# Projections by pairs, first stacks loaded from ScalarE's queue, values projected last, six maxima of the next pair moved ahead

**Profile.** The page is one execution under the profiler, slowest core; times in us unless marked ns, Lnnn a source line. Parts: engine busy times, 40 slices in busy tenths (PEclk is TensorE's granted clock), DMA queues, the critical chain, the costliest instruction groups (busy, mean ns, idle before and its releaser), DMA issues.

```text
span 840.8 us, 12763 instructions
## 1 busy us (share of the span) xinstructions
PE 748.8 (89%) x3844; PEld 389.3 (46%) x3877; DVE 459.4 (55%) x963; ACT 311.2 (37%) x478; POOL 181.2 (22%) x204
## 2 busy tenths in 40 slices
PE   5977699999899999888897799999999999999992
PEld 2633143433333334254442256656555666666551
DVE  2637698998898883352475433155212333333266
ACT  1522046656556656632354433221112222222131
POOL 5423021222122132221011100003761000000472
PEclk9989599999999999999999899999999999999997
DMA  9473735246245202214011149401221222222243
GB/s 269 159 172 94 177 57 118 53 85 120 53 84 119 50 13 46 48 44 151 3 27 30 24 142 349 135 1 38 100 76 44 88 87 87 87 87 76 81 126 113
DMA packets 79440, 78.03 MB, mean 93 GB/s; under 512 B 33486, under 2 KB 71195, under 8 KB 77851
## 3 DMA queue, kind: packets, MB, share of 16 engines
q1 hardware_dynamic: 69676, 60.75, 27.4%
q10 hardware_dynamic: 6648, 8.34, 3.3%
q0 software_dynamic: 3072, 8.39, 3.1%
HBM read 47.05 MB, written 25.03 MB: 86 GB/s over the span
## 4 chain that ended last, share of the span: by engine, by line
PE 65%; DVE 14%; issue 8%; POOL 4%; DMA 4%; ACT 3%; SPq 1%; DVEq 0%; another core or an unknown queue 0%; ACTq 0%; POOLq 0%
PE PS L1224 10%; PE PS L1297 10%; DVE tops L1429 7%; PE PS L977 6%; PE PS L1233 5%; PE PS L1316 5%; PE PS L964 5%; PE PS L918 5%; PE PS L1091 4%; POOL region_r L678 3%; PE PS L936 3%; PE PS L1121 2%; PE PS L1105 2%; PE PS L1062 2%; PE PS L1131 1%
## 5 line engine op out<-in xcount | busy, mean ns | idle before, releaser
L1429 DVE TENSOR_REDUCE tops<-PS 128x1 f32<-128x512 f32 (+3 forms) x304 | 180.7, 650 | 26.2 <-PE PS L922 14.1
L745 ACT ACTIVATE region_r<-PS 128x1024 f32<-128x1024 f32 (+2 forms) x192 | 145.1, 809 | 102.8 <-PE PS L964 102.5
L918 PE MATMUL PS<-region_r 96*128 96x128 bf16 (+3 forms) x576 | 111.5, 285 | 13.9 <-DVE tops L1429 12.2
L1224 PE MATMUL PS<-feat_b,region_s 128*128 128x512 f32 x256 | 118.0, 607 | 0.5 <-DVE region_m L1819 0.5
L964 PE MATMUL PS<-region_r 128*128 128x512 bf16 (+3 forms) x374 | 87.2, 328 | 9.6 <-DMA region_r<-region_r 4.5
L918 PEld LDWEIGHTS PS<-region_r 96*128 96x128 bf16 x576 | 44.8, 100 | 97.4 <-DVE tops L1429 78.6
L1297 PE MATMUL PS<-region_r,region_m 128*128 x188 | 88.7, 594 | 0.4 <-ACT region_m L858 0.4
L977 PE MATMUL PS<-region_r 128*32 128x512 f32 (+3 forms) x768 | 82.3, 503 | 7.2 <-DVE region_s L1505 6.3
L613 POOL TENSOR_SCALAR_AFFINE_SELECT region_r<-region_r 128x512 f32<-128x512 f32 x64 | 40.8, 637 | 179.3 <-ACT region_r L745 179.3
L1224 PEld LDWEIGHTS PS<-feat_b,region_s 128*128 128x128 f32 x256 | 49.5, 195 | 51.9 <-issue 49.8
L1759 DVE TENSOR_TENSOR region_w<-region_m,PS 128x512 f32<-128x512 f32 x32 | 22.0, 687 | 85.9 <-PE PS L1224 72.7
(11 more groups left out here) (143 smaller groups left out, 871.4 us busy)
## 6 DMA issues: line engine op xcount, KB each, us to landing
region_r<-in_rw_dram SPq DMA_DIRECT2D x12, 1024.0 KB, 12.1
slots_x_d<-ntop SPq DMA_DIRECT2D x8, 768.0 KB, 4.5
region_m<-slots_x_d SPq DMA_DIRECT2D x47, 128.0 KB, 2.0
slots_y_d<-region_m SPq DMA_DIRECT2D x47, 128.0 KB, 1.7
q_parts_d<-region_m SPq DMA_DIRECT2D x8, 384.0 KB, 2.5
k_parts_d<-region_m SPq DMA_DIRECT2D x8, 384.0 KB, 2.6
region_r<-q_parts_d SPq DMA_DIRECT2D x8, 384.0 KB, 5.0
region_r<-k_parts_d SPq DMA_DIRECT2D x8, 384.0 KB, 7.4
```

The source lines that it names most:

```text
L745: act.activation(probs[:, st % A.slots, 2 * hp:2 * hp + 2, q0:CH], PS[:, 2 + 2 * hp:4 + 2 * hp, q0:CH], ACT.Exp, scale=SCALE).then_inc(s.e ...
L918: mm = pe.matmul(bank[:, a * w:(a + 1) * w], q_st[0:STACK, p, h0 + a, i * P:(i + 1) * P], k_st[0:STACK, p, h0 + a, k0:k0 + w], start=(a == ...
L1224: mm = pe.matmul(PS[:, 2 * (h % 2) + w, :], ws[:, k, h * P:(h + 1) * P], feat_b[:, k, n * CH:(n + 1) * CH], start=(k == 0), stop=(k == KD ...
L1429: v.tensor_reduce(tops[:, h0:h0 + nh, i, kc], PS[:, banks[k % len(banks)], 0:nh * w].rearrange("p (a w) -> p a w", a=nh), AX.X, ALU.max).t ...
```

**Timings so far.**

| | before |
|---|---|
| median of 3 runs | 843.52 us (841.39 to 847.26) |
| profiled execution | 842.62 us |
| its span in the profile | 840.8 us |
| TensorE matmuls busy | 748.8 us (89%) |
| VectorE busy | 459.4 us (55%) |
| ScalarE busy | 311.2 us (37%) |
| GpSimd busy | 181.2 us (22%) |
| largest shares of the chain that ended last | PE 65%, DVE 14%, issue 8%, POOL 4%, DMA 4% |

**Computes.**

```python
qkv = x @ w_qkv
q, k, v = jnp.split(qkv, 3, axis=-1)
q, k, v = (to_heads(q), to_heads(k), to_heads(v))
q = q * gate[None, :, :, None]                 # sigmoid of a learned gate, by position
scores = jnp.einsum('bhqd,bhkd->bhqk', q, k) / scale
scores = jnp.where(jnp.asarray(causal), scores, -jnp.inf)
attn = jax.nn.softmax(scores, axis=-1)
out = jnp.einsum('bhqk,bhkd->bhqd', attn, v)
```

**Change tried.** The items are projected in the order in which pairs use them: for each batch, the first query and key tile of both chunks, then the second. TensorE no longer projects the values between the chunks but behind all items. Banks 0 to 3 of PSUM take items in turn by `it % 4`, and the gate's four matmuls go to banks 4 to 7. ScalarE loads the stacks of pair zero behind the first part of item 6 and those of pair one behind that of item 12; before, SyncE loaded them behind the stores of items 7 and 15. The units of pair zero are spread over 14 places, six behind items 10 to 15 and eight behind the halves of the values; before, three units each lay at six places and the rest behind them. Six units of pair one (`head_units`) move from the steps of pair zero to the place ahead of its first scores. The diff, cut:

```diff
+        self.head_units = 6
@@ units_of
-        return range(self.nu * at // (4 * sum(cost)), ...)
+        head = self.head_units if first else 0
+        rest = self.nu - head
+        return range(head + rest * at // (4 * sum(cost)), head + rest * (at + cost[e]) // (4 * sum(cost)))
@@
-        EARLY_UNITS = [range(3 * e, 3 * e + 3) for e in range(6)]
+        ORDER = [(n, m) for n0 in range(0, NCH, CPB) for m0 in range(2) for n in range(n0, n0 + CPB) for m in (m0, m0 + 2)]
+        KEYS_AFTER, VALUES_AFTER, UNITS_AFTER = 7, 9, 10
+        SLOTS = N_ITEMS - UNITS_AFTER + 2 * NCH
+        EARLY_UNITS = [range(SELF.nu * e // SLOTS, SELF.nu * (e + 1) // SLOTS) for e in range(SLOTS)]
@@ SyncE
-            for n in range(NCH):
-                for m in range(4):
-                    store_parts(4 * n + m, n, m, (q_parts_d, k_parts_d)[m // KD], m % KD)
-                if n == CPB - 1:
-                    wait_stored(4 * CPB)
-                    sync.wait_ge(set_up, 5)
-                    load_stacks(ss, 0, 0)
-            load_stacks(ss, 1, 1)
+            for it, (n, m) in enumerate(ORDER):
+                store_parts(it, n, m, (q_parts_d, k_parts_d)[m // KD], m % KD)
@@ ScalarE
+            for it in range(N_ITEMS):
+                part1(it)
+                if it:
+                    part2(it - 1)
+                if it == CPB * KD - 1 + ITEMS:
+                    act.wait_ge(set_up, 5)
+                    load_stacks(act, ss, 0, 0)
+                if it == UNITS_AFTER + 2:
+                    load_stacks(act, ss, 1, 1)
+            part2(N_ITEMS - 1)
             for n in range(NCH):
                 b, c = divmod(n, CPB)
-                part1(4 * n)
-                for it in range(4 * n + 1, 4 * n + 4):
-                    part1(it)
-                    part2(it - 1)
-                part2(4 * n + 3)
                 for v in range(2):
                     act.wait_ge(v_ready, 2 * n + v + 1)
@@ TensorE, pair_turn
+                    if first:
+                        for k in range(A.head_units):
+                            max_unit(A, s, 1, 1, k, A.unit_banks)
                     pe.wait_ge(s.top_rows_in, 48 * (n + 1))
@@ TensorE, projections
-            pe.wait_ge(gate_out, 4)
-            for n in range(NCH): ...
+            for it, (n, m) in enumerate(ORDER):
+                pe.wait_ge(xT_in[n], 16)
+                if it >= 4:
+                    pe.wait_ge(whole_ready, it - 3)
+                for k in range(KD):
+                    mm = pe.matmul(PS[:, it % 4, :], wqkv_s[:, k, m * P:(m + 1) * P], feat_a[:, k, n * CH:(n + 1) * CH],
+                                   start=(k == 0), stop=(k == KD - 1))
+                mm.then_inc(projected, 1)
+                if it == KEYS_AFTER:
+                    project_keys()
+                if it == VALUES_AFTER:
+                    project_values()
+                if it == UNITS_AFTER:
+                    first_units(range(0))
+                if it >= UNITS_AFTER:
+                    first_units(EARLY_UNITS[it - UNITS_AFTER])
             for n in range(NCH):
                 for v in range(2):
                     if n:
+                        pe.wait_ge(v_taken, 2 * n + v - 1)
                     ...
+                    first_units(EARLY_UNITS[N_ITEMS - UNITS_AFTER + 2 * n + v])
@@ VectorE
+            for it, (n, m) in enumerate(ORDER):
+                take_whole(it, m, n % CPB)
+                if it:
+                    take_rest(it - 1)
+                if it == N_ITEMS - 1:
+                    take_rest(it)
+                if it == KEYS_AFTER:
+                    take_keys()
+                if it == VALUES_AFTER:
+                    v.wait_ge(set_up, 5)
+                    take_values()
+                if it >= UNITS_AFTER:
+                    first_units(EARLY_UNITS[it - UNITS_AFTER])
+            for units in EARLY_UNITS[N_ITEMS - UNITS_AFTER:]:
+                first_units(units)
@@ VectorE, self_attention
                 split_tops(0)
+                for k in range(A.head_units):
+                    take_unit(A, s, 1, k, A.unit_banks)
                 pair_turn(0)
```

More of the change, by code:

```diff
@@ L126, in units_of @@
         at = sum(cost[:e]) * 4 + cost[e] * quarter
-        return range(self.nu * at // (4 * sum(cost)), self.nu * (at + cost[e]) // (4 * sum(cost)))
+        head = self.head_units if first else 0
+        rest = self.nu - head
+        return range(head + rest * at // (4 * sum(cost)), head + rest * (at + cost[e]) // (4 * sum(cost)))
     def unit_bank(self, k):
@@ L396, in decoder_layer, with load_stacks @@
         S_OUT = 16 * GH
+        def load_stacks(engine, s, n, p):
+            for st, order, src_d in ((q_st, QUERY_PARTS, q_parts_d), (k_st, KEY_PARTS, k_parts_d)):
+                for r0, r1, s0, count, copies in row_groups(order):
+                    src = src_d[s0:s0 + count, bass.ds(n, 1)].rearrange("s o (d h) t -> d (s o) (h t)", d=HD)
+                    if copies > 1:
+                        src = src.to_broadcast([HD, copies, GH * S])
+                    dst = st[r0 * HD:r1 * HD, p, :, :].rearrange("r h t -> r (h t)")
+                    engine.dma_start(dst, src).then_inc(s.stacks_in[p], 16)
         @block.sync
@@ L425, in wait_stored @@
                     sync.wait_ge(parts_stored[r], 16 * len(range(r, items, ITEMS)))
[L427 to L434, removed]
             def give_output(s, n, c):
@@ L462, in self_attention @@
                 store_top_rows(A, s, 0, 0)
-                load_stacks(s, 2, 2)
+                load_stacks(sync, s, 2, 2)
                 sync.wait_ge(v_ready, 2 * NCH)
@@ L472, in self_attention @@
                         sync.wait_ge(s.scores_ready, 2 * A.ns * (n + 1))
-                        load_stacks(s, n + RING, n % RING)
+                        load_stacks(sync, s, n + RING, n % RING)
                     give_output(s, n, 1)
@@ L620, in pair @@
                             stage(A, s, n + 1, (p + 1) % RING)
+                pool.wait_ge(v_taken, 2 * NCH)
                 stage(A, s, 0, 0)
@@ L701, in _ @@
                 act.wait_ge(gate_ready, k + 1)
-                act.activation(gate[:, k // 2, (k % 2) * CH:(k % 2 + 1) * CH], PS[:, k, :], ACT.Copy).then_inc(gate_out, 1)
+                act.activation(gate[:, k // 2, (k % 2) * CH:(k % 2 + 1) * CH], PS[:, 4 + k, :], ACT.Copy).then_inc(gate_out, 1)
             act.dma_start(wk_s, w_k.rearrange("(k p) n -> p k n", p=P)).then_inc(wk_in, 16)
@@ L887, in _ @@
             for k in range(4):
-                pe.matmul(PS[:, k, :], gate_rows[:, 0, (k // 2) * P:(k // 2 + 1) * P],
+                pe.matmul(PS[:, 4 + k, :], gate_rows[:, 0, (k // 2) * P:(k // 2 + 1) * P],
                           phase_s[:, (k % 2) * CH:(k % 2 + 1) * CH], start=True, stop=True).then_inc(gate_ready, 1)
@@ L893, in project_keys @@
                 pe.wait_ge(wk_in, 16)
+                pe.wait_ge(gate_out, 4)
                 for g in range(NG):
@@ L1048, in _ @@
             pe.wait_ge(wqkv_in, 16)
-            pe.wait_ge(gate_out, 4)
-            for n in range(NCH):
[L1051 to L1058, removed]
-                    if n:
[L1060 to L1069, removed]
+            for it, (n, m) in enumerate(ORDER):
[14 more added lines that the diff above has]
+                    first_units(EARLY_UNITS[it - UNITS_AFTER])
+            for n in range(NCH):
+                for v in range(2):
+                    if n:
+                        pe.wait_ge(v_taken, 2 * n + v - 1)
                     for u in range(2):
@@ L1075, in _ @@
                     mm.then_inc(v_ready, 1)
-                    if last:
-                        first_units(EARLY_UNITS[4 + v])
-            first_units(range(EARLY_UNITS[-1].stop, SELF.nu))
+                    first_units(EARLY_UNITS[N_ITEMS - UNITS_AFTER + 2 * n + v])
             pe.wait_ge(whole_ready, N_ITEMS)
@@ L1394, in take_values, with take_whole @@
                                     bv_b[0:SKV].rearrange("p (g h d) -> p g h d", g=NG, h=GH), ALU.add).then_inc(ctx_step, 1)
-            def take_whole(it, make):
+            def take_whole(it, m, c):
                 r = it % ITEMS
@@ L1401, in take_whole @@
                     v.wait_ge(rest_ready, it - ITEMS + 1)
-                make(whole[:, r, :]).then_inc(whole_ready, 1)
+                if m < KD:
+                    v.tensor_tensor(whole[:, r, :], PS[:, it % 4, :], gate[:, m, c * CH:(c + 1) * CH], ALU.mult).then_inc(whole_ready, 1)
+                else:
+                    v.tensor_copy(whole[:, r, :], PS[:, it % 4, :]).then_inc(whole_ready, 1)
             def take_rest(it):
@@ L1409, in take_rest @@
                 v.tensor_tensor(rest[:, r, :], whole[:, r, :], parts[:, r, 0, :], ALU.subtract).then_inc(rest_ready, 1)
[L1411 to L1424, removed]
             def take_unit(A, s, n, k, banks):
@@ L1437, in _ @@
             v.wait_ge(gate_out, 4)
-            for n in range(NCH):
-                if n == CPB:
```

(8 more changed lines are left out.)

**Predicted.** The prediction took one chain from the opening to the end as the bound: 843.5 us less 5 net for earlier maxima and 3.5 for six maxima moved into the top-row wait gives 835.0 us, between 829 and 842.

**After the run.** About level: a run takes 0.38% more time than it did.

| | before | changed |
|---|---|---|
| median | 844.53 us (20 runs, 840.62 to 847.26) | 847.51 us (20 runs, 844.09 to 852.34) |
| profiled execution | 842.62 us | 847.60 us |
| its span | 840.8 us | 845.8 us |

The changed kernel is slower, by less than half a percent: the ratio of its runs to those of before is 1.0038, 95% interval 1.0022 to 1.0054. A second comparison, made later, gave 1.0034 (1.0011 to 1.0056).

What follows compares the result with a forecast made beforehand.

Steps and rivals of the forecast that it cites:

- The opening: Stretch ahead of the first scores (103.31 us), bound by its own chain; what it loses, the end loses; gains 5 and 3.5 us.
- The maxima start 8 to 10 us earlier: In the opening: first load after four items, not eight, starts at about 36 us, not 44; maxima start 8 to 10 us earlier.
- Six items among the maxima cost about 4 us more than four: Ahead of the first scores: six items lie among the maxima, not four; the two more cost about 2 us each.
- The values' matmuls mostly hide under VectorE's reductions: Among the maxima: eight halves of the values, where two lay, mostly hide under VectorE's reductions; no separate cost given.
- Stores no longer queue behind the load: In the opening: item stores no longer queue behind the first load of stacks; part of the 8 to 10 us lead.
- Six maxima moved ahead keep 3.5 us: Between last maximum and first scores: six maxima of pair one fill the 5 us wait; 3.9 us moved, about 3.5 kept.
- The load of x could hold up the top rows: Slower case: loads hold up stores of items 10 to 15, later x the top rows, costing over 8.5 us; about 847 us.

**Why the prediction was wrong.**

The forecast was 835.0 us, between 829 and 842; the kernel got slower, from 844.53 to 847.51 us. The opening was forecast to give 8.5 us, 5 by earlier maxima and 3.5 by maxima moved into a wait. It gave nothing. The largest cause is that the projections of the values, which had filled idle time of TensorE, now stand in TensorE's queue between maxima: the maxima behind the last item took 8.3 us longer, and with the values projected between the items the kernel took 841.88 us, 0.9972 of before. Two bursts of loads, the stacks of pair one and x, take the remainder of the lead and more.

Point by point, with the means of two traces of each kernel:

- **The maxima start 8 to 10 us earlier.** They started 13.5 us earlier (48.6 against 62.2 us). The load behind them was issued from 32.4 us on, where the prediction had 36, and 44.3 us before. Part of that is a wait for the gate's copies that TensorE no longer has, which the prediction did not see: in the first pair of traces the projections start at 13.10 and not 16.21 us, and of this lead 2 us are left at the store of item 4 (33.20 and not 35.16 us).
- **Six items among the maxima cost about 4 us more than four.** This stretch, from the first maximum to those behind the last item, took 23.2 us and not 15.5, 7.6 us more. ScalarE issued the load of pair one in the midst of it, from 58.2 to 61.7 us, and split no item meanwhile; the next store on the chain took 6.32 us. With that load put back behind the items the stretch took 19.8 us, 4.3 us more than before, so the forecast of 4 us holds for the items and left out the load. The last maximum then ended 6 us sooner, at 93.33 us, and the kernel took 841.91 us.
- **The values' matmuls mostly hide under VectorE's reductions.** This is the step that failed: the sum put them at nothing. The stretch behind the items took 27.5 us and not 19.2, 8.3 us more. Only two banks of PSUM hold maxima there. TensorE fills both, VectorE empties them in 1.4 us while TensorE spends 1.73 us on a half of the values, then VectorE waits for the next maximum. One slot with three maxima is 3.13 us long: VectorE reduces for 1.89 us of it and waits for 1.24. With half of the values' matmuls left out it was 2.27 us: the difference, 0.86 us, is the whole of the work left out. With the values projected between the items the same maxima took 18.5 us, on average 2.2 us for three. So by these numbers somewhat more than half of the values' time comes through, where the prediction had next to none. About 1.9 of the 8.3 us are the clock: TensorE was busy for 1.96 of the 6 us from 66 to 72 us, waiting for late stores, the granted clock was 0.50 from 72 to 77 us, and the first half took 3.41 us (3.48 in the second trace). In the kernel with the load of pair one behind the items the clock was 1.00 there, the first half took 1.73 us and the stretch 25.6 us. Before, three of the four chunks' values were projected while the items waited for ScalarE, GpSimd and the stores (3.62 us each, at 24.85, 35.17 and 47.59 us).
- **Stores no longer queue behind the load.** They do not queue, and they wait all the same: a store that takes 2.5 us alone took 10.59 us during the first load, issued from the other queue. The Trainium skill, "DMA: Bandwidth & Descriptors", section "Issuing engines are not separate DMA queues", says that transfers issued from SyncE and ScalarE run on the same 16 DMA engines and interleave. The trace agrees: 10.59 against 2.52 us.
- **Six maxima moved ahead keep 3.5 us.** Right, though VectorE is less full there than the prediction says (24.09 of the 31 us from 100 to 131 us): from the first scores to the second transpose pair zero took 27.15 and 27.17 us before, and 23.60 us in both traces of the changed kernel.
- **The load of x could hold up the top rows.** The prediction named it, together with items held up by both loads, as the way to end slower, at about 847 us. It gave slower by over 1% a chance of 0.04, though both its 847 us and the measured 847.51 lie within 1%, which had 0.46. It happened: the top rows landed in 4.98 us and not 1.85, and from the last maximum to the first scores it took 8.1 us and not 5.2. With the load of x issued behind the top rows it took 5.3 us, and the kernel 844.50 us. That 847 us came so near is in part luck: that case had neither the values in it nor a lead of 13.5 us. The transfer on the chain, before:

```profile
101.32 1.85 DMA region_r<-region_r
```

Sum of the opening: -13.5 + 7.6 + 8.3 + 2.9 - 3.6 = +1.7 us, as measured at the transpose of pair one's top rows, near 130 us. The medians differ by 3.0 us. Behind that transpose the change touches nothing, and two traces of the kernel before differ there by 6.3 us, more than the two kernels do, so only what repeats in both traces of each can be read:

- To the last values of the self attention the changed kernel was 1.1 us faster (220.76 us in both traces against 222.10 and 221.71; in the first pair it was 0.3 us ahead there, 352.29 against 352.56). The granted clock from 330 to 350 us was 1.00 in both, 0.93 and 0.91 before.
- From there to the first matmul of the shared expert it took 140.9 us in both traces, before 137.6 and 144.2: no difference can be read. In the first pair this stage cost 3 us, with a granted clock of 0.81 from 445 to 500 us against 0.91 (one output projection took 3.62 us against 1.99). The second trace of before has the same (0.81, and 3.53 us), so it is not the change's doing alone.
- From there to the end it took 352.6 and 353.4 us, before 350.6 and 350.7. About 2.1 us of it is one store of the experts that landed late in both traces (3.79 and 3.83 us against 1.71 and 1.72). A transfer of instructions runs beside it there and not in the traces of before; that this is what delays it is not shown.

So the opening explains why the 8.5 us did not come; by these traces, about 2 of the 3 us by which the kernel got slower lie in that one store.

**What to carry to other kernels.**

Work placed in an engine's idle time is free only there. Before it is moved, look at who waits for that engine at the new place, and how many buffers lie between: with two banks, a slot of three reductions of 0.7 us was 3.13 us long with 1.73 us of other matmuls in it, 2.27 us with 0.86, and on average 2.2 us with none. A transfer moved to another queue still shares the DMA engines, so ask of each load which small transfer on the chain is in flight with it, here the stores of the items and the top rows.

**What the runs showed of the hardware.**

With work taken off TensorE its clock stayed at half. In both cases it was 0.50 (1.2 GHz) at the start of the maxima behind the last item, after TensorE had waited for stores. With the values' matmuls between the maxima the granted clock was 1.00 (2.4 GHz) from 78 to 98 us, and a unit's matmul took 0.39 us; with them gone it was 0.50 from 80 to 94 us, and the same matmul took 0.62 us. TensorE waits for VectorE between units there, and so part of what the removal saved may have been lost again, at most 2.2 us, since VectorE was busy for 11.81 of these 14 us. With half of the values' matmuls left out the clock was 0.54 from 77 to 82 us, where the changed kernel had 0.99.

Small transfers pay for a bulk load that another engine issued: the last of the three transfers of top rows, 8 KB each, landed in 1.85 and 1.84 us before, and in 4.98 and 4.79 us beside the load of x.
